# Rotary addition on GpSimd and the softmax scale in the rotation table

## The edit

The rotation's addition moves from VectorE's program into GpSimd's, right behind each product with the sine table, with the same waits. The cosine and sine tables are multiplied by HEAD to the power of -1/4, which both queries and keys get, so that the scores come out scaled by HEAD to the power of -1/2; the instruction that scaled the negated maximum is gone, and the exponential takes `neg_max` as its bias and no scale.

```diff
-    SCALE = float(HEAD) ** -0.5
...
-                act.wait_ge(bias_done, u + 1)
+                act.wait_ge(max_done, u + 1)
...
-                    e = act.activation(place, merged_row, ACT.Exp, bias=exp_bias[:, s:s + 1], scale=SCALE, accum_out=sums[:, s:s + 1])
+                    e = act.activation(place, merged_row, ACT.Exp, bias=neg_max[:, s:s + 1], accum_out=sums[:, s:s + 1])
...
+            def rotate(fill):
+
+                r = ROPE_NO[fill]
+                pool.wait_ge(by_cos_done, r + 1)
+                pool.wait_ge(by_sin_done, r + 1)
+                if fill[0] == "k":
+                    place, parts = k_rot[:, fill[1], :], (by_cos[:, r % 2, 0:SEEN], swapped[:, r % 2, 0:SEEN])
+                else:
...
+                pool.tensor_tensor(place, *parts, ALU.add).then_inc(rotated, 1)
...
             for fill in fills_of(-1):
                 if fill[0] != "v":
                     by_sin(fill)
+                    rotate(fill)
             for u in range(UNITS):
                 if u:
                     mask(u - 1)
                 for fill in fills_of(u):
                     if fill[0] != "v":
                         by_sin(fill)
+                        rotate(fill)
...
-            def rotate(fill):
...
-                dve.tensor_tensor(place, *parts, ALU.add).then_inc(rotated, 1)
...
-                dve.wait_ge(max_done, u + 1)
-                dve.tensor_scalar(exp_bias[:, :], neg_max[:, :], SCALE, None, ALU.mult).then_inc(bias_done, 1)
...
                 for chunk in splits_after(n):
                     split_w(chunk)
-                if fill[0] != "v":
-                    rotate(fill)
...
                 normalise(u)
-                for fill in keys:
-                    rotate(fill)
                 for fill in others[:1]:
                     drain(fill)
                 for chunk in places[1]:
                     split_w(chunk)
-                for fill in others:
-                    if fill[0] == "q":
-                        rotate(fill)
...
-    cos, sin = np.cos(angle).astype(np.float32), np.sin(angle).astype(np.float32)
+
+
+    share = float(HEAD) ** -0.25
+    cos, sin = ((f(angle).astype(np.float64) * share).astype(np.float32) for f in (np.cos, np.sin))
```

More of the change, by code:

```diff
@@ L198, in attention_and_ffn @@
         neg_max = sb(ctx, "neg_max", [P, SUBS])
-        exp_bias = sb(ctx, "exp_bias", [P, SUBS])
         sums = sb(ctx, "sums", [P, SUBS])
@@ L264, in attention_and_ffn @@
         v_hi_done, v_split = sem("v_hi_done"), sem("v_split")
-        scores_done, row_merged, halo_masked, max_done, bias_done, exp_done = (
-            sem("scores_done"), sem("row_merged"), sem("halo_masked"), sem("max_done"), sem("bias_done"), sem("exp_done"))
+        scores_done, row_merged, halo_masked, max_done, exp_done = (
+            sem("scores_done"), sem("row_merged"), sem("halo_masked"), sem("max_done"), sem("exp_done"))
         inv_done, probs_done, pt_done, pt_hi_done, pt_split, masks_done = (
@@ L799, in by_sin @@
                 pool.tensor_tensor(part, part, table, ALU.mult).then_inc(by_sin_done, 1)
+            def rotate(fill):
[5 more added lines that the diff above has]
+                else:
+                    g, pair = divmod(fill[1], 2)
+                    if g >= 2:
+                        pool.wait_ge(scores_done, BLOCKS * (g - 1))
+                    place = q_rot[:, g % 2, :, 2 * pair:2 * pair + 2, :].rearrange("p a h q -> p h a q")
+                    parts = (v[:, r % 2, :].rearrange("p (h a q) -> p h a q", h=2, q=SUB) for v in (by_cos, swapped))
+                pool.tensor_tensor(place, *parts, ALU.add).then_inc(rotated, 1)
             def mask(u):
```

## The computation

```python
def _rope(t, pos):
    ...
    t1, t2 = (t[..., :half], t[..., half:])
    return jnp.concatenate([t1 * cos - t2 * sin, t1 * sin + t2 * cos], axis=-1)
...
q = _rope(q, pos)
k = _rope(k, pos)
qg = q.reshape(B, S, N_KV_HEADS, G, HEAD_DIM)
scores = jnp.einsum('bqhgd,bshd->bhgqs', qg, k) * sm_scale
allowed = (j <= i) & (j > i - SLIDING_WINDOW)
scores = jnp.where(allowed[None, None, None], scores, neg)
attn = jax.nn.softmax(scores, axis=-1)
out = jnp.einsum('bhgqs,bshd->bqhgd', attn, v).reshape(B, S, N_Q_HEADS * HEAD_DIM)
return out @ wo
...
x = _layernorm(x + attention(x))
x = _layernorm(x + ffn(x))
```

## Baseline

| what | value |
|---|---|
| time, median of 3 (lowest to highest) | 259.27 us (258.91 to 259.83) |
| span of the profiled execution, its slowest core (4) | 274.1 us, mean granted clock 0.881 |
| core 0 of the same execution, the one read below | 258.1 us, mean granted clock 0.979 |
| core 0, 150 to 160 us: TensorE busy | 10.00 of 10 us |
| core 0, 50 to 60 us: TensorE, VectorE, ScalarE, GpSimd busy | 9.20, 8.71, 6.15, 4.35 of 10 us |
| core 0, whole span: TensorE, VectorE, ScalarE, GpSimd busy | 239.23, 201.05, 150.18, 83.42 us |

### One profiled run, no edit

One profiled execution on the slowest core, in us unless ns is written; L12 is line 12 of the kernel. 1 busy time (PEld: TensorE's weight loads), 2 busy tenths in 40 slices (PEclk: granted clock), 3 DMA queues, 4 the chain that ended last, 5 costly groups with the idle time before them and its releaser, 6 DMA issues.

```text
span 274.1 us, 4319 instructions; the slowest of 8 cores (255.7 to 274.1 us)
## 1 busy us (share of the span) xinstructions
PE 255.8 (93%) x1539; PEld 232.0 (85%) x1539; DVE 200.6 (73%) x315; ACT 151.1 (55%) x327; POOL 80.7 (29%) x97
## 2 busy tenths in 40 slices
PE   5699989989999999899999999999999999999990
PEld 1599878988898798789998999888789999999980
DVE  2468989988989989988988847747655258576445
ACT  3366578368388478378557735456433256646211
POOL 0013446554264474354451414403300000000001
PEclk9689999999999999998888888888888888888887
DMA  6998524242345534543253410453121156786002
GB/s 144 290 302 233 176 78 116 79 144 88 115 153 155 153 119 154 154 155 115 77 192 117 140 55 0 153 150 99 42 77 48 32 172 146 277 211 166 0 0 77
DMA packets 12261, 35.30 MB, mean 129 GB/s; under 512 B 1488, under 2 KB 2128, under 8 KB 12240
## 3 DMA queue, kind: packets, MB, share of 16 engines
q1 hardware_dynamic: 12240, 35.03, 42.8%
HBM read 34.50 MB, written 0.52 MB: 128 GB/s over the span
## 4 chain that ended last, share of the span: by engine, by line
PE 67%; DVE 15%; ACT 8%; issue 6%; DMA 3%; SPq 1%; ACTq 0%; DVEq 0%
PE ps_out L373 7%; PE ps_out L374 7%; PE ps_out L375 7%; PE ps_proj L373 6%; PE ps_proj L374 6%; PE ps_proj L375 6%; PE ps_proj L426 6%; PE ps_scores L439 4%; ACT probs L678 3%; DMA x_raw<-x_cols 3%; ACT w_hi L643 2%; DVE w_lo L838 2%; PE ps_o L374 2%; PE ps_o L373 2%; PE ps_o L375 2%
## 5 line engine op out<-in xcount | busy, mean ns | idle before, releaser
L838 DVE TENSOR_TENSOR w_lo<-w_raw,w_hi 128x1024 fp32r<-128x1024 f32 (+2 forms) x67 | 78.1, 1174 | 13.1 <-ACT w_hi L643 13.1
L643 ACT ACTIVATE w_hi<-w_raw 128x1024 fp32r<-128x1024 f32 (+2 forms) x74 | 65.6, 914 | 3.2 <-DMA w_raw<-weights 2.7
L799 POOL TENSOR_TENSOR swapped<-swapped,cos_sin 128x512 f32<-128x512 f32 (+1 forms) x24 | 29.2, 1216 | 72.4 <-ACT swapped L664 72.4
L678 ACT ACTIVATE probs<-ps_scores,exp_bias 128x128 f32<-128x128 f32 x64 | 22.7, 366 | 39.1 <-DVE exp_bias L920 39.1
L373 PE MATMUL ps_proj<-x_hi,w_hi 128*128 128x256 f32 (+1 forms) x128 | 39.9, 312 | 0.8 <-DVE by_cos L874 0.4
L809 POOL TENSOR_SCALAR_AFFINE_SELECT masked<-pt_hi 128x512 fp32r<-128x512 f32 x32 | 28.9, 927 | 36.9 <-ACT pt_hi L685 36.9
L374 PE MATMUL ps_proj<-x_lo,w_hi 128*128 128x256 f32 (+1 forms) x128 | 38.1, 298 | 0.0
L375 PE MATMUL ps_proj<-x_hi,w_lo 128*128 128x256 f32 (+1 forms) x128 | 38.1, 298 | 0.0
L373 PE MATMUL ps_out<-w_hi,o_hi 128*128 128x512 f32 x64 | 27.5, 430 | 0.0
L374 PE MATMUL ps_out<-w_lo,o_hi 128*128 128x512 f32 x64 | 27.0, 421 | 0.0
L375 PE MATMUL ps_out<-w_hi,o_lo 128*128 128x512 f32 x64 | 27.0, 421 | 0.0
(11 more groups left out here) (139 smaller groups left out, 620.3 us busy)
## 6 DMA issues: line engine op xcount, KB each, us to landing
w_raw<-weights SPq DMA_DIRECT2D x47, 512.0 KB, 4.1
w_raw<-weights SPq DMA_DIRECT2D x16, 256.0 KB, 3.6
w_raw<-weights SPq DMA_DIRECT2D x11, 320.0 KB, 5.0
x_raw<-x_cols SPq DMA_DIRECT2D x4, 192.0 KB, 5.2
rows<-x_rows SPq DMA_DIRECT2D x1, 512.0 KB, 12.4
out<-rows SPq DMA_DIRECT2D x2, 256.0 KB, 2.3
cos_sin<-rope SPq DMA_DIRECT2D x1, 384.0 KB, 8.6
outside_sb<-outside SPq DMA_DIRECT2D x1, 256.0 KB, 12.3
```

Of the source, the lines that this page charges most:

```text
L643: act.activation(w_hi[:, split_slot(chunk), 0:wide], w_raw[:, raw_slot(chunk), 0:wide], ACT.Copy).then_inc(w_hi_done, 1)
L678: e = act.activation(place, merged_row, ACT.Exp, bias=exp_bias[:, s:s + 1], scale=SCALE, accum_out=sums[:, s:s + 1])
L799: pool.tensor_tensor(part, part, table, ALU.mult).then_inc(by_sin_done, 1)
L838: dve.tensor_tensor(out_, full, hi, ALU.subtract).then_inc(done, 1)
```

## On the chip

New time over old: 0.9727, so faster.

| kernel | median | lowest to highest | to before |
|---|---|---|---|
| before | 259.33 us | 258.91 to 259.83 (4 runs) | 1 |
| after | 252.44 us | 251.85 to 252.62 (4 runs) | 0.9727 (0.9711 to 0.9742) |

The profiled execution of after took 252.6 us, its eight cores 248.6 to 250.9 us. Core 1 (250.3 us, mean granted clock 0.992) is read here against core 0 of before (258.1 us). Core 0 of before had a granted clock of 0.60 between 7 and 14 us; core 4 of after had 0.55 there and still took only 250.2 us, so that is not the difference. Runs in which the cores of one die ran at a lower granted clock are left out of every median and ratio of a change given here.

The account below looks back on a forecast made before the run. TensorE and VectorE were taken to fill the attention units, with only TensorE's 5 to 8 us of probability waits winnable; 3.6 us won less 1.0 lost gave net 2.6 off 259.3, so 256.7 us, range 253.6 to 260.0.

Parts of the forecast that it names:

- VectorE bounds the attention units, and TensorE's waits are what can be won: Attention units, 30 to 170 us: TensorE's waits for normalised probabilities, 8.2 us by weight loads, 5.0 by multiplies, cap the gain.
- GpSimd's additions take VectorE's time back: VectorE's SBUF-only operations stand still during GpSimd's; about half of 16.3 + 2.7 us saved stays, some 9 us.
- The scale shortens each wait by about 0.2 us: Bias instruction between maximum and exponentials goes; each of 8 waits for normalised probabilities should shrink by about 0.2 us.
- Of 8 waits of about 1 us, only 0.45 us each is won, 3.6 us in all: TensorE's waits for normalised probabilities in 8 of 16 units: 0.45 us won in each, 3.6 us in sum.
- Four units with a key tile lose 0.25 us each, 1.0 us in all: GpSimd's addition falls on VectorE's product with the inverse sums, up to 1 us later; four units lose 0.25 us each.

## Looking back

### Why the prediction was wrong

The main cause of the measured 6.9 us is the addition's move from VectorE to GpSimd: with that part alone the kernel took 254.6 us, 4.7 us less, and TensorE's waits for the normalised probabilities fell from 8.2 to 2.2 us. With the scale's part too, and all buffers kept at their places, it took 254.27 us, 5.0 us less. The last 1.8 us came from where the buffers lie, which nobody had set out to change: with `exp_bias` gone the streamed activations start 32 bytes lower, by their sizes at multiples of 64 bytes, and in a projection without a gap their matmuls follow each other in 113.5 ns and not 118.

Point by point:

- **VectorE bounds the attention units, and TensorE's waits are what can be won: right, but the list of waits was short by one kind.** The waits for the probabilities, in 8 of 16 units (8.2 us by weight loads, 5.0 by multiplies), had only 1.1 and 0.3 us left after the change. Beside them TensorE's projections waited for VectorE to read the PSUM banks that they write, 3.0 us by weight loads and 1.7 by multiplies, and these waits went to nothing with the addition. The forecast had put the 5 to 8 us of the first kind as all that a faster VectorE can win.
- **GpSimd's additions take VectorE's time back: right in mechanism; that the size fits is luck.** The forecast kept some 9 us of what leaves VectorE; its busy time went from 201.05 us (core 0 before) to 191.65 (core 1 after), 9.4 us. But the forecast had 19.0 us of instructions leave and half stay, and by their lines 23.8 us left, because GpSimd had blocked the additions on VectorE too (0.92 us each on average for 128x512, not 0.68). The subtractions of weights grew from 78.5 to 87.5 us.
- **The scale shortens each wait by about 0.2 us: right on average.** That part alone cut the 8 waits by 1.9 us and the time by 2.0 us. Beside the moved addition it brings 0.3 to 0.4 us, which is not clear of noise.
- **Of 8 waits of about 1 us, only 0.45 us each is won, 3.6 us in all: the first step that failed.** The forecast itself had 9 us of relief against 8.2 us of waits and then allowed for less than half. The waits fell by 7.1 us. With both parts of the change and the buffers at their old places, the two units that had ended in waits of 1.36 and 1.90 us became 1.2 and 1.7 us shorter (9.71 to 8.53 and 10.25 to 8.54 us between the starts of the scores), and six units without a wait kept their length within 0.03 us. Before the change VectorE had waited for another engine for only 10.7 us of the 140 us from 30 to 170 us, never over 0.5 us at a time, so what it saves early in a unit is probably still there at the wait; this is a reading of the traces, and no run tests it by itself.
- **Four units with a key tile lose 0.25 us each, 1.0 us in all: failed.** The block itself came as forecast: the product with the inverse sums grew from 0.69 to 1.30 us in five units with a key tile and to 0.91 in the sixth. But TensorE waited for the probabilities behind only the first of them, 0.49 us, as long as before the change (0.47 us). The last four had no wait before the change either, so they had slack.
- **The masks: a cost that the forecast lacked.** GpSimd is busy for over 90% of each 10 us between 20 and 60 us in the trace after, its masks come after its additions, and TensorE waits twice for them, 3.3 us by weight loads. The two units in which this happens became 0.75 and 0.40 us longer with the buffers at their old places (8.86 to 9.61 and 9.57 to 9.97 us).
- **The waits for the banks: a gain that the forecast lacked.** The first unit shows it. Before, VectorE added up a query and a key tile (1.50 and 0.56 us) ahead of its first work on the scores, so that it took up the scores 4.2 us after TensorE began them (27.39 to 31.57 us); after, 2.4 us (26.72 to 29.11), and TensorE's first unit took 8.26 us instead of 9.97 (distance of the starts of the scores). Its wait for the probabilities did not change (0.47 and 0.49 us); what went were two waits of the projections for banks, 0.76 and 0.84 us by weight loads.
- **The buffers' places: a term that the forecast lacked.** A dead buffer of 16 bytes per partition, put back where `exp_bias` was, costs 1.8 us (254.27 against 252.44 us) with every instruction unchanged. As an estimate from the traces of before (core 0) and after (core 1): the 384 matmuls of the query projections follow each other in 118.4 and 114.8 ns on average, 1.4 us, and 168 matmuls of the feed-forward part that stream y in 118.3 and some 114.7 ns, 0.6 us, together 2.0 us against 1.8 measured; the masked probabilities' matmuls, which got slower, take some of it back.

The waits close the sum of the two intended parts. With the buffers at their old places, TensorE's waits for probabilities, banks and masks fell from 11.2 to 4.2 us by weight loads and from 6.7 to 3.3 us by multiplies, 7.0 and 3.4 us less; the measured 5.0 us lie between.

Without the places the time would have been 254.3 us, within the range of 253.6 to 260.0 and yet twice the gain that was forecast; the error in the waits, all kinds together, is 2.4 us, that of the missing term 1.8 us.

### What to carry to other kernels

Where an engine runs almost without gaps and another waits for it now and then, compare its whole relief with the sum of all waits for it, those for its reads of a bank too: the smaller of the two is a better first estimate than a share of the waits. Here 9.4 us of relief met 8.2 and 3.0 us of waits, and 5.0 us came of it after a new wait had taken its part. Moving work to an engine that blocks the relieved one in turn can pay although half of the saving or more is lost in blocks, as long as they fall into units where the bounding engine has slack; then look at what else the new engine makes (the masks here), as that comes later. And when a change adds or drops even a tiny buffer, compare the distance between equal matmuls in both traces before all of the difference is put down to the change's idea.

### What the runs showed of the hardware

- Where fp32 operands start in SBUF matters to TensorE. A removed buffer moved all behind it by 32 bytes. In a stretch without a gap, 256-column matmuls that stream `x` followed each other in 113 to 113.5 ns where the tensor starts (by the sizes of the buffers) at a multiple of 64 bytes and in 118 ns where it starts 32 past one, at a granted clock of 1.00 and so at 2.4 GHz (on average over a whole trace 114.8 and 118.4 ns; for `y` some 114.7 and 118.3). This held both ways: with the buffer put back into the kernel after, and with it moved to the end in the kernel before. The masked probabilities, 512 columns, went from 231 to 234 ns when they lost the multiple of 64 (means of over 60 distances). Only these two places were run, so that 64 is the step that counts is not shown. The 384-column matmuls of the key tiles stayed at 173 to 178 ns in either place, and the 512-column matmuls of the last feed-forward product, whose streamed weights did not move but whose other operand did, went from 233 to some 230 ns after the change, so the rule has a part that these runs do not show. The Trainium skill, page "TensorE: Matmul & The Clock Gate", section "Back-to-back issue gap", gives N / 2.4 + 2.5 ns for an isolated matmul, an estimate of 109 ns at 256 columns, and warns that pairs of weight load and multiply go at a pace set by both; both paces measured here lie above that figure.
- A GpSimd instruction and a VectorE instruction with both operands in SBUF exclude each other whole, and take turns: in one unit with a key tile of the kernel after, a GpSimd product ended at 98.55 us, VectorE's subtraction 1.08 us later at 99.63, GpSimd's addition at 100.51 and VectorE's next product 0.54 us after that, at 101.05. A GpSimd addition of 128x512, which takes 1.29 us where nothing blocks it (at 37.70 us), lasts 1.89 us on average. VectorE's product with the cosine, which reads one operand from PSUM, took 0.69 us in both kernels.
- The same 128x512 fp32 work takes VectorE 0.68 us and GpSimd 1.29 us, and yet the move pays, since GpSimd's time is off the path but for the two waits for masks.
